# One fused attention and expert block on one core: key and value tiles 12 to 15 turned from singles into two more pairs, with the steps of the tokens' places dealt out by a table

## The chip, the cores and the metric

The kernel runs on one core of one Trainium2 chip. The metric is the device time of one execution in microseconds, as the median of several runs. A profiled execution gives its own time, its span from the first to the last instruction, and a trace of every engine.

## What is computed

The input is `x`, 2 sequences of 4096 tokens with 512 channels, in float32. The output is x + attention(xn) + ffn(xn), with xn the layer norm of x without scale.

```python
# attention, 32 heads of 16; k, v and q pass a relu, there is no softmax over tokens
qkv = relu(einsum('bnc,oc->bno', xn, qkv_weight))
vk = einsum('bnhe,bnhd->bhed', concat(v, 1), k)        # one 17 x 16 sum per head and sequence
vk_q = einsum('bhed,bnhd->bnhe', vk, q)
y = (vk_q[..., :16] / (vk_q[..., 16:] + EPS)) @ proj_weight.T + proj_bias
# ffn: encoder, 64 channels, router over 8 experts, the best 2 of them, decoder, layer norm
cont = sigmoid(xn @ enc_w + enc_b) @ s2c_w + s2c_b
probs = softmax(relu(cont @ r_w1 + r_b1) @ r_w2 + r_b2)
topw, topi = top_k(probs, 2)
moe = sum over the two experts of topw * expert(cont)
dec = sigmoid(sigmoid(moe @ c2s_w + c2s_b) @ dec_w + dec_b)
out = layernorm(dec) * ln_g + ln_b
```

## The kernel before

Every engine has a program written out by hand in its own order; the engines meet only at semaphores. All products are made in float32 quality from fp32r parts: each operand is split into a high part (a copy by ScalarE) and a low part (a subtraction by VectorE), and a product is three matmuls (high by high, low by high, high by low). There are four stages. A, `front`: 16 blocks of 512 tokens are normed, turned, stored split (`xs`) to memory, encoded and routed. B, `keyvalue`: keys, values and their sum over the tokens, and the dispatch of the tokens to experts. C, `experts`. D, `decode`. The change is in stage B, with small effects in A and on the map of the on-chip memory.

Stage B goes over 64 tiles of 128 tokens, in blocks of four tiles in the order `KV_ORDER`. Tile 0's projections are made at the end of stage A. Tiles below `PAIR0` = 16 and from `PAIR1` = 60 on are single. For a single tile n TensorE makes `project(n, "k")` (12 matmuls of 512 columns), `outer(n - 1)` (8 matmuls of 258 columns, the sum of key times value of the tile before), `beside(n)` and `project(n, "v")` (12). ScalarE takes the relu and high part of each (`kh`, `v`), and VectorE the low part (`key(n)`, `value(n)`: L1294 and L1299). The projections use three banks in turn, so each product waits (`free`) until the bank of the product three before it is read.

Tiles 16 to 59 go as 22 pairs q = 8 to 29. Two tiles by two halves of the channels make a 2 x 2 block product, and `pair` computes it with seven products of six matmuls, M1, M6, M7, M5, M2, M3, M4, in place of eight. For that it needs sums of parts of the tokens' data (`sums(q)`, four operations of VectorE on `xf`, L1345 to L1351), their high parts (`high`, ScalarE, L1118) and low parts (`low`, VectorE, L1306), and sums of parts of the weights (`ta` to `td`, made by `weight_sums` beside tiles 4 to 10, L1314 to L1325). VectorE then combines the seven products in the buffers `part0` to `part3` (`combine`, L1359). The sums of pair q + 1 are made at the start of pair q; those of the first pair after the value of tile `PAIR0 - 2`, their low parts between the key and the value of tile `PAIR0 - 1`. `xf` is an unsplit, turned copy of the tokens' data, which stage A stores for the blocks in `IN_PAIRS` (`keep`: four ScalarE copies, and one 1 MB store).

The tokens' places (which slot of which expert each token goes to) are computed by `dispatch_dve`, a generator of twenty steps of one to seven VectorE operations, called between `key(n)` and `value(n)`. Before, two steps are called beside each of the tiles 0 to 4 and 7 to 11:

```python
for n in range(PAIR0):
    key(n, bank(n, 0)[:, :])
    if n < RANK_AT or X_CNT < n:
        next(dispatch, None)
        next(dispatch, None)
```

At tile `RANK_AT` = 5 and the next one, `beside` makes two matmuls on TensorE that rank and count the tokens, with copies on ScalarE; they wait for step 9 and are waited for by step 11. Steps 19 and 20 write `idx1` and `idx2` and count up `idx_out`. GpSimd then sends the tokens' rows to their slots with 128 indirect DMAs (`scatter`, L1041), three beside each single tile from `SCATTER_AT` = 13 on and six beside each pair.

SP's queue issues all other loads in order: at the start of stage B the four weights for `ta` to `td` (L996) and `wp_raw` (L998); then for each block p the 2 MB of `xs` once block p - 2 is done (L1004), and behind it two loads of 512 KB of `xf` (L1011), each after a wait for the buffer, or for `idx_out` with the first two. `wp_raw`, the weights of the output projection, is split beside tiles 20 to 23.

Of the kernel before, what the change touches and what calls it, by code (L numbers as in the profile page):

```python
# [9 lines left out]
F32R = mybir.dt.float32r  # L10
I32 = mybir.dt.int32

P = 128
# [5 lines left out]
TT = TOK // P  # L19
# [30 lines left out]

KV_ORDER = (14, 15, 8, 9, 10, 11, 12, 13, 1, 2, 3, 4, 5, 6, 7, 0)

PAIR0, PAIR1 = 16, 60
IN_PAIRS = sorted(KV_ORDER[PAIR0 // NT:PAIR1 // NT])


# [21 lines left out]
class Memory(dict):  # L78
# [7 lines left out]
    def put(self, stages, name, shape, dt=F32):  # L86
        size = 4
        for n in shape[1:]:
            size *= n
        step = 512 if size >= 512 else 32  # L90
        size = (size + 31) // 32 * 32
        taken = sorted((a, b) for a, b, s in self.placed if set(s) & set(stages))
        at = (self.floor + step - 1) // step * step
        for a, b in taken:
            if at + size <= a:
                break
            at = max(at, (b + step - 1) // step * step)
        assert at + size <= self.nc.sbuf_usable_end, (name, at + size)
        self.placed.append((at, at + size, stages))
        self[name] = self.nc.alloc_sbuf_tensor_at(name, list(shape), dt, offset=at)  # L100
        return at

    def split(self, stages, name, shape):

        self.put(stages, name + "_h", shape, F32R)
        at = self.put(stages, name + "_l", shape, F32R)
        self[name + "_raw"] = self.nc.alloc_sbuf_tensor_at(name + "_raw", list(shape), F32, offset=at)
# [19 lines left out]
def place(nc):  # L127
# [64 lines left out]
        put("A", f"es{i}", [P, 2 * EH + 2], F32R)  # L192


    split("BbeC", "wp", [P, KC, DIM])
    for n in ("kh", "kl"):
        put("Bbe", n, [P, 2, DIM], F32R)
    put("Bbe", "v", [P, 2, KC, VROW], F32R)
    for n in "abcd":
        split("Bb", "t" + n, [P, 2, DIM])  # L200
    put("b", "ss", [P, 2, 4, 2, P], F32R)
    for i in range(4):
        put("b", f"part{i}", [P, DIM])
    for i in range(2):
        put("b", f"xf{i}", [P, KC, 2 * P])
    put("BbeC", "total", [P, KC, VW])
    put("BbeC", "mask", [P, HG, HD])
    for n in ("num", "numm"):
# [565 lines left out]

RANK_AT, CLOSE_AT = 5, TT // 2
SCATTER_AT = 13

W_T = KC + 1 + 2 * KC  # L780
W_WP = W_T + 4
# [168 lines left out]
def keyvalue(nc, d, T, S, both):  # L950
# [3 lines left out]
    with ExitStack() as ctx:  # L954
# [38 lines left out]
        @block.sync  # L993
        def _(sp):
            for n, k, c in (("ta", 0, 0), ("tb", 1, 0), ("tc", 1, 2), ("td", 0, 2)):
                sp.dma_start(T[n + "_raw"][:, :, :], d["wkv"][k].rearrange("p (c n) -> p c n", c=KC)[:, c:c + 2, :])\  # L996
                    .then_inc(S["w_in3"], 16)
            sp.dma_start(T["wp_raw"][:, :, :], d["wqp"][1].rearrange("p (c n) -> p c n", c=KC)).then_inc(S["w_in0"], 16)  # L998
            for p in range(2, NB):
                if p - 2 < PAIR0 // NT:  # L1000
                    sp.wait_ge(S["v_done"], (p - 2) * NT + NT)
                else:
                    sp.wait_ge(S["mul_done"], product_done(2 * (p - 2) + 1, M4))
                sp.dma_start(f32(xs[p % 2][:, :, :, :]), d["xs"][KV_ORDER[p]]).then_inc(S[f"xsb_in{p % 2}"], 16)  # L1004
                if PAIR0 // NT <= p < PAIR1 // NT:
                    for q in (2 * p, 2 * p + 1):
                        if q < Q0 + 2:
                            sp.wait_ge(S["idx_out"], 2)
                        else:
                            sp.wait_ge(S["sl_out"], split_done(q - 2, S4))  # L1010
                        sp.dma_start(xf[q % 2][:, :, :], d["xf"][KV_ORDER[p]][:, :, q % 2 * 2 * P:(q % 2 + 1) * 2 * P])\  # L1011
                            .then_inc(S[f"xf_in{q % 2}"], 16)
            for t in range(4):
                sp.wait_ge(S[f"slot_in{t}"], 16 * 2 * TT // 4)
            sp.wait_ge(S["eidx_out"], 1)
            sp.wait_ge(S["mul_done"], product_done(Q1 - 1, M4))
            sp.wait_ge(S["kl_out"], PAIR1)
            sp.wait_ge(S["vl_out"], PAIR1)
            load_slots(sp, d, T, S, 0)
            load_expert(sp, d, T, S, 0)  # L1020
            sp.wait_ge(S["gt_in0"], 16)
            sp.wait_ge(S["part_in0"], 48)

        @block.gpsimd
        def _(pool):
            pool.memset(T["sc0"][:, 0:32, :], 0.0).then_inc(S["b_consts"], 1)
            pool.memset(T["sc1"][:, 0:32, :], 0.0).then_inc(S["b_consts"], 1)
            pool.memset(T["mask"][:, :, :], 1.0).then_inc(S["b_consts"], 1)
            pool.wait_ge(S["b_consts"], 3)
            pool.affine_select(out=T["mask"][:, :, :], in_=T["mask"][:, :, :], compare_op=ALU.is_ge, fill=0.0, base=0,  # L1030
                               pattern=[[-HD, HG], [0, HD]], channel_multiplier=1).then_inc(S["b_consts"], 1)
            pool.wait_ge(S["b_consts"], 4)
            pool.affine_select(out=T["mask"][:, :, :], in_=T["mask"][:, :, :], compare_op=ALU.is_ge, fill=0.0, base=HD - 1,
                               pattern=[[HD, HG], [0, HD]], channel_multiplier=-1).then_inc(S["b_consts"], 1)
            sent = 0

            def scatter(count):
                nonlocal sent
                for k in range(sent, min(sent + count, 2 * TT)):
                    t, second = divmod(k, 2)  # L1040
                    pool.indirect_dma_start(  # L1041
                        d["slots"][:, :],
                        bass.IndirectOffsetOnAxis(ap=T["idx2" if second else "idx1"][:, t:t + 1], axis=0),
                        T["ctok"][:, t, :], None).then_inc(S[f"slot_in{t % 4}"], 16)
                    sent += 1

            def beside(n):
                pool.wait_ge(S["kl_out"], n + 1)
                scatter(1)
                pool.wait_ge(S["vl_out"], n + 1)  # L1050
                scatter(2)

            pool.wait_ge(S["idx_out"], 2)
            for n in range(SCATTER_AT, PAIR0):
                beside(n)
            for q in range(Q0, Q1):
                for u in (U3, K_EVEN, K_ODD):
                    pool.wait_ge(S["post_out"], sum_done(q, u))
                    scatter(2)
            for n in range(PAIR1, TT):  # L1060
                beside(n)
            for t in range(4):
                pool.wait_ge(S[f"slot_in{t}"], 16 * 2 * TT // 4)
# [6 lines left out]
        def _(act):  # L1070
# [49 lines left out]
            def pair(q):  # L1120
                n = 2 * q
                act.wait_ge(S["mul_done"], product_done(q, M1))
                if q == Q0:
                    act.wait_ge(S["idx_out"], 2)
                else:
                    act.wait_ge(S["kl_out"], n - 1)
                act.activation(part[0][:, :], pair_bank(q, M1)[:, :], ACT.Copy).then_inc(S["m1_out"], 1)
                if q + 1 < Q1:
                    act.wait_ge(S["mul_done"], product_done(q, M6))
                    high(q + 1, S2)  # L1130
                    act.wait_ge(S["mul_done"], product_done(q, M7))
                    high(q + 1, S3)
                if n == HALF:
                    totals(0)
                act.wait_ge(S["outer_done"], n)
                act.wait_ge(S["post_out"], sum_done(q, V_ODD))
                value(n + 1, part[3][:, :])
                if q + 1 < Q1:
                    act.wait_ge(S["mul_done"], product_done(q, M5))
                    high(q + 1, S1)  # L1140
                act.wait_ge(S["post_out"], sum_done(q, K_EVEN))
                key(n, part[0][:, :])
                act.wait_ge(S["post_out"], sum_done(q, V_EVEN))
                value(n, part[1][:, :])
                if q + 1 < Q1:
                    act.wait_ge(S["mul_done"], product_done(q, M3))
                    high(q + 1, S4)
                act.wait_ge(S["post_out"], sum_done(q, K_ODD))
                key(n + 1, part[2][:, :])
                beside(n)  # L1150
                beside(n + 1)
# [139 lines left out]
        def _(dve):  # L1291
# [106 lines left out]
            dispatch = dispatch_dve(dve, T, S)  # L1398
            for n in range(PAIR0):
                key(n, bank(n, 0)[:, :])  # L1400
                if n < RANK_AT or X_CNT < n:
                    next(dispatch, None)
                    next(dispatch, None)
                if n == PAIR0 - 1:
                    for s in range(4):
                        low(Q0, s)
                value(n, bank(n, 1)[:, :], n)
                weight_sums(n)
                if n == PAIR0 - 2:
                    sums(Q0)  # L1410
# [786 lines left out]
```

## Time and profile before

| | |
|---|---|
| median of 3 runs | 1877.35 us (1875.84 to 1878.33) |
| profiled execution | 1876.23 us, span 1874.2 us |
| TensorE (PE) | 1840.9 us busy, 98% of the span |
| VectorE (DVE) | 1240.3 us, 66% |
| ScalarE (ACT) | 815.0 us, 43% |
| GpSimd (POOL) | 412.1 us, 22% |
| mean granted clock of TensorE | 0.997 |

Stage A ends at about 477 us, stage B runs to about 872 us. Times in the rows are microseconds from the start of the span, if not marked ns. PE stands for TensorE's matmuls, PEld for its weight loads, DVE, ACT, POOL and SP for the other engines; L1299 is line 1299 of the kernel before. A matmul's shown duration overlaps the next one's, so its pace is read from the starts. A row with x4 holds four instructions. The bracket at the end of a row is the time in which the engine was idle before it, and what ended that.

### The profile page before, as it was taken

To read this page: it belongs to the slowest core of one execution; us is meant where nothing else is said; L and a number is where in the kernel's file an instruction comes from. 1 tells how busy PE (TensorE), PEld (TensorE's weight loads), DVE (VectorE), ACT (ScalarE), POOL (GpSimd) and SP (SyncE) were. 2 spreads that over 40 slices of the span, in tenths; PEclk is the share of its full clock that TensorE was granted. 3 is DMA by queue.
4 is the path that set the end of the run, shared out by engine and by line. 5 is a ranking of instruction groups with operands and counts; after the bars stand their busy time and mean duration, and the time that the engine had idled before them with its cause. 6 is when DMAs were issued, how large, how long until landed. Compare 5 with 4: busy or idle time off the path is not lost. (4 is left out here: it accounts for less than half of the span.)

```text
span 1874.2 us, 25339 instructions
## 1 busy us (share of the span) xinstructions
PE 1840.9 (98%) x8792; PEld 1524.1 (81%) x8792; DVE 1240.3 (66%) x2344; ACT 815.0 (43%) x1407; POOL 412.1 (22%) x467
## 2 busy tenths in 40 slices
PE   7999999999999999999999999999999999999998
PEld 5888888888788888887888788888888888888886
DVE  6555565564565888884898755666666666666666
ACT  4555545554222444433787523333333333333333
POOL 2000000000003555530110243222222222333330
PEclk9999999999999999999999999999999999999999
DMA  6652524533314444432788521222222222222211
GB/s 219 240 197 120 197 94 182 204 142 132 119 56 147 152 152 152 152 123 89 228 251 267 166 79 53 89 96 95 95 96 95 96 95 89 81 85 85 96 51 68
DMA packets 105149, 244.70 MB, mean 131 GB/s; under 512 B 30576, under 2 KB 52928, under 8 KB 97472
## 3 DMA queue, kind: packets, MB, share of 16 engines
q1 hardware_dynamic: 96752, 234.53, 35.3%
q0 software_dynamic: 8272, 8.57, 1.7%
q8 instruction: 71, 1.16, 0.2%
q14 instruction: 54, 0.44, 0.1%
HBM read 160.47 MB, written 82.58 MB: 130 GB/s over the span
## 5 line engine op out<-in xcount | busy, mean ns | idle before, releaser
L649 DVE TENSOR_TENSOR spl<-sp_t,sph 128x512 fp32r<-128x512 f32 x128 | 88.6, 692 | 195.1 <-ACT sph L449 195.1
L111 PE MATMUL AB_E<-xs,enc_h 128*128 128x512 f32 x512 | 207.3, 405 | 1.2 <-DVE xs L637 1.1
L1913 PE MATMUL D_D<-dec_h,rateh 128*128 128x512 f32 x512 | 200.4, 391 | 2.2 <-DVE ratel L2021 1.2
L113 PE MATMUL AB_E<-xs,enc_h 128*128 128x512 f32 x512 | 200.3, 391 | 0.0
L112 PE MATMUL AB_E<-xs,enc_l 128*128 128x512 f32 x512 | 199.9, 390 | 0.0
L1914 PE MATMUL D_D<-dec_l,rateh 128*128 128x512 f32 x512 | 199.9, 390 | 0.0
L1915 PE MATMUL D_D<-dec_h,ratel 128*128 128x512 f32 x512 | 199.4, 389 | 0.0
L445 ACT ACTIVATE sp_t<-AB_E,cols 128x512 f32<-128x512 f32 x128 | 88.2, 689 | 203.4 <-PE AB_E L113 200.7
L1041 POOL DMA_INDIRECT slots_scratch<-ctok,idx x128 | 131.4, 1027 | 202.9 <-DVE part L1359 85.6
L1756 POOL DMA_INDIRECT ga<-eo_scratch,idx x64 | 66.4, 1037 | 485.2 <-DVE ratel L2021 466.1
L1812 ACT ACTIVATE rate<-D_Y,cols 128x512 f32<-128x512 f32 x128 | 87.9, 687 | 116.7 <-PE D_Y L1894 116.7
L2021 DVE TENSOR_TENSOR ratel<-rate,rateh 128x512 fp32r<-128x512 f32 x128 | 88.0, 687 | 62.8 <-ACT rateh L1820 62.8
L1913 PEld LDWEIGHTS D_D<-dec_h,rateh 128*128 128x128 f32 x512 | 96.1, 188 | 24.3 <-DVE ratel L2021 2.1
L111 PEld LDWEIGHTS AB_E<-xs,enc_h 128*128 128x128 f32 x512 | 96.5, 188 | 23.0 <-DVE xs L637 5.7
L113 PEld LDWEIGHTS AB_E<-xs,enc_h 128*128 128x128 f32 x512 | 96.3, 188 | 21.1
L1915 PEld LDWEIGHTS D_D<-dec_h,ratel 128*128 128x128 f32 x512 | 96.1, 188 | 20.9
L1914 PEld LDWEIGHTS D_D<-dec_l,rateh 128*128 128x128 f32 x512 | 96.1, 188 | 20.4
L112 PEld LDWEIGHTS AB_E<-xs,enc_l 128*128 128x128 f32 x512 | 96.7, 189 | 17.6
L1763 POOL TENSOR_TENSOR xd<-xd,bias 128x512 f32<-128x512 f32 x64 | 82.6, 1293 | 31.5 <-ACT q L1794 17.0
L390 POOL TENSOR_TENSOR ve<-mv,eps 128x4 f32<-128x4 f32 x15 | 3.0, 199 | 382.3 <-DVE mv L624 382.3
L1663 DVE SCALAR_TENSOR_TENSOR hidl<-C_H,hidh 128x512 fp32r<-128x512 f32 x117 | 80.0, 684 | 5.6 <-ACT hidh L1541 1.3
L1820 ACT ACTIVATE rateh<-rate 128x512 fp32r<-128x512 f32 x128 | 81.0, 633 | 4.1
(421 smaller groups left out, 4750.1 us busy)
## 6 DMA issues: line engine op xcount, KB each, us to landing
xs_scratch<-xs SPq DMA_DIRECT2D x16, 2048.0 KB, 8.8
xsd<-xs_scratch SPq DMA_DIRECT2D x15, 2048.0 KB, 7.8
xs<-xs_scratch SPq DMA_DIRECT2D x14, 2048.0 KB
wt<-ew_scratch SPq DMA_DIRECT2D x39, 513.0 KB, 3.8
xd<-in_x SPq DMA_DIRECT2D x16, 1024.0 KB, 5.5
out_y<-out SPq DMA_DIRECT2D x64, 256.0 KB, 2.0
x<-in_x SPq DMA_DIRECT2D x15, 1024.0 KB, 5.7
xf_scratch<-xt SPq DMA_DIRECT2D x11, 1024.0 KB, 8.4
```

Source lines behind the costliest of these rows:

```text
L111: pe.matmul(out, w_hi, x_hi, start=start, stop=False)
L112: pe.matmul(out, w_lo, x_hi, start=False, stop=False)
L113: return pe.matmul(out, w_hi, x_lo, start=False, stop=stop)
L445: act.activation(T["sp_t"][:, m % 2, :], bE[m % 2][:, :], ACT.Tanh, bias=T["enc_b"][:, m:m + 1], scale=0.5).then_inc(S["sp_out"], 1)
L649: dve.tensor_tensor(T["spl"][:, n % 3, :], T["sp_t"][:, m % 2, :], f32(T["sph"][:, n % 3, :]), ALU.subtract)\
L1041: pool.indirect_dma_start(d["slots"][:, :], bass.IndirectOffsetOnAxis(ap=T["idx2" if second else "idx1"][:, t:t + 1], axis=0), T["ctok"][: ...
L1763: pool.tensor_tensor(x[i % 3][:, t, :], x[i % 3][:, t, :], T["bias"][:, :], ALU.add).then_inc(S["xb_out"], 1)
L1812: act.activation(rate[:, k % 2, :], bY[:, :], ACT.Tanh, bias=T["c2s_b"][:, k:k + 1], scale=0.5)\
L1913: pe.matmul(bD[t][:, :], rateh[:, n % 3, o], T["dec_h"][:, k, :], start=(k == 0), stop=False)
L1914: pe.matmul(bD[t][:, :], rateh[:, n % 3, o], T["dec_l"][:, k, :], start=False, stop=False)
L1915: m = pe.matmul(bD[t][:, :], ratel[:, n % 3, o], T["dec_h"][:, k, :], start=False, stop=(k == HC - 1))
L2021: dve.tensor_tensor(ratel[:, n % 3, :], rate[:, k % 2, :], f32(rateh[:, n % 3, :]), ALU.subtract)\
```

## The change

`PAIR0` becomes 12: tiles 12 to 15 are two more pairs, 24 in all. Block 9 joins `IN_PAIRS`. The dispatch has to be over earlier, so its twenty steps are called by the table `PLACE_STEPS`, three at most beside one tile, ending at tile 10; the ranking matmuls are at tiles 4 and 5. `sums` of the first pair stand after the value of tile 10, the low parts beside tile 11. In the memory map `ss`, `xf`, `part2` and `part3` are now alive in all of stage B beside the dispatch's tiles, and `wp` in its later part alone; therefore `wp_raw` is loaded later, ahead of the `xf` load of the third pair, after `idx_out`. The scatters all stand beside pairs. Two waits for `idx_out` (SP before the first two `xf` loads, ScalarE in the first pair) are gone.

```diff
-PAIR0, PAIR1 = 16, 60
+PAIR0, PAIR1 = 12, 60
...
-    split("BbeC", "wp", [P, KC, DIM])
+    split("beC", "wp", [P, KC, DIM])
...
-    put("b", "ss", [P, 2, 4, 2, P], F32R)
+    put("Bb", "ss", [P, 2, 4, 2, P], F32R)
     for i in range(4):
-        put("b", f"part{i}", [P, DIM])
+        put("Bb" if i > 1 else "b", f"part{i}", [P, DIM])
     for i in range(2):
-        put("b", f"xf{i}", [P, KC, 2 * P])
+        put("Bb", f"xf{i}", [P, KC, 2 * P])
...
-RANK_AT, CLOSE_AT = 5, TT // 2
-SCATTER_AT = 13
+RANK_AT, CLOSE_AT = 4, TT // 2
+
+PLACE_STEPS = (2, 2, 3, 3, 0, 0, 3, 2, 2, 2, 1, 0)
...
-            sp.dma_start(T["wp_raw"][:, :, :], d["wqp"][1].rearrange("p (c n) -> p c n", c=KC)).then_inc(S["w_in0"], 16)
...
                     for q in (2 * p, 2 * p + 1):
-                        if q < Q0 + 2:
+                        if q >= Q0 + 2:
+                            sp.wait_ge(S["sl_out"], split_done(q - 2, S4))
+                        if q == Q0 + 2:
                             sp.wait_ge(S["idx_out"], 2)
-                        else:
-                            sp.wait_ge(S["sl_out"], split_done(q - 2, S4))
+                            sp.dma_start(T["wp_raw"][:, :, :], d["wqp"][1].rearrange("p (c n) -> p c n", c=KC))\
+                                .then_inc(S["w_in0"], 16)
...
             pool.wait_ge(S["idx_out"], 2)
-            for n in range(SCATTER_AT, PAIR0):
-                beside(n)
...
                 act.wait_ge(S["mul_done"], product_done(q, M1))
-                if q == Q0:
-                    act.wait_ge(S["idx_out"], 2)
-                else:
+                if q > Q0:
                     act.wait_ge(S["kl_out"], n - 1)
...
                 key(n, bank(n, 0)[:, :])
-                if n < RANK_AT or X_CNT < n:
-                    next(dispatch, None)
+                for _ in range(PLACE_STEPS[n]):
                     next(dispatch, None)
```

## Rows read from the trace of the kernel before

**Rows 1.** Waits of TensorE, 477 to 890 us: total, times, longest.

```profile
PE A_L L568 <- DVE rhh L665: 1.5, 1, 1.5
...
PE B_A L1208 <- DVE v L1299: 1.4, 2, 0.9
```

**Rows 2.** Windows, columns: window, its us, then busy us (instructions) by engine, granted clock, DMA.

```profile
494.16:587.25 93.09, 93.09 (x464) 79.10 (x463) 50.05 (x81) 22.86 (x38) 6.57 (x7) 1.00 0.27 99
599.75:840.80 241.05, 240.92 (x1218) 204.24 (x1218) 208.98 (x397) 96.22 (x196) 118.46 (x115) 1.00 0.41 145
```

**Rows 3.** Timeline of ScalarE: start us, us, line, what; in brackets the idle time before it.

```profile
564.49 0.60 ACT L1101 ACTIVATE kh<-AB_E 128x512 fp32r<-128x512 f32 x1 [2.12 <-PE AB_E L286]
...
570.91 0.60 ACT L1101 ACTIVATE kh<-B_KV 128x512 fp32r<-128x512 f32 x1 [2.12 <-PE B_KV L286]
...
599.62 0.58 ACT L1127 ACTIVATE part<-AB_E 128x512 f32<-128x512 f32 x1
...
611.10 0.58 ACT L1127 ACTIVATE part<-AB_E 128x512 f32<-128x512 f32 x1
```

**Rows 4.** Timeline of VectorE, tiles 0 to 3.

```profile
492.29 0.69 DVE L1299 SCALAR_TENSOR_TENSOR v<-AB_E,v 128x512 fp32r<-128x512 f32 x1
...
501.07 0.68 DVE L880 TENSOR_REDUCE s<-pos 128x64 f32<-128x512 f32 x1
...
503.23 0.69 DVE L886 TENSOR_REDUCE m<-prob 128x64 f32<-128x512 f32 x1
504.23 0.69 DVE L1299 SCALAR_TENSOR_TENSOR v<-B_KV,v 128x512 fp32r<-128x512 f32 x1 [0.31 <-ACT v L1104]
...
507.49 0.68 DVE L877 TENSOR_TENSOR scr<-prob,m 128x512 f32<-128x512 f32 x1
...
508.93 0.69 DVE L880 TENSOR_REDUCE s<-pos 128x64 f32<-128x512 f32 x1
```

**Rows 5.** Timeline of TensorE, outer products of tiles 0 and 2.

```profile
493.13 0.36 PE L1208 MATMUL B_A<-v,kh 128*128 128x258 f32 x1 [0.86 <-DVE v L1299]
...
506.05 0.28 PE L1208 MATMUL B_A<-v,kh 128*128 128x258 f32 x1
```

**Rows 6.** Timeline of VectorE, tile 10 and the first pairs.

```profile
557.22 1.22 DVE L1325 TENSOR_TENSOR td_l<-td_raw,td_h 128x1024 fp32r<-128x1024 f32 x1
...
586.25 1.49 DVE L1306 TENSOR_TENSOR ss<-xf,ss 128x256 fp32r<-128x256 f32 x4
588.08 0.69 DVE L1299 SCALAR_TENSOR_TENSOR v<-AB_E,v 128x512 fp32r<-128x512 f32 x1 [0.34 <-ACT v L1104]
...
600.69 0.42 DVE L1345 TENSOR_TENSOR xf<-xf 128x256 f32<-128x256 f32 x1
```

**Rows 7.** Timeline of TensorE, first and second pair.

```profile
588.62 0.39 PE L944 MATMUL AB_E<-tc_h,ss 128*128 128x512 f32 x1
...
589.98 0.39 PE L944 MATMUL AB_E<-tb_h,ss 128*128 128x512 f32 x1
...
605.15 0.39 PE L944 MATMUL AB_E<-wk_h,xs 128*128 128x512 f32 x1
```

**Rows 8.** Timeline of SP's DMA issues.

```profile
487.64 0.36 SPq L996 DMA_DIRECT2D ta_raw<-in_wkv  x1
489.46 0.75 SPq L998 DMA_DIRECT2D wp_raw<-in_wqp  x1
...
587.45 0.33 SPq L1004 DMA_DIRECT2D xs<-xs_scratch  x1
```

**Rows 9.** Window of 596 to 597 us, columns as in rows 2.

```profile
596.00:597.00 1.00, 1.00 (x6) 0.84 (x5) 1.00 (x3) 0.32 (x1) 0.07 (x1) 1.00 0.09 32
```

**Rows 10.** DMA issues of 484 to 502 us: count, KB, us to landing.

```profile
wp_raw<-in_wqp SPq DMA_DIRECT2D x1, 1024.0 KB, 9.7
```

**Rows 11.** Window of one encoder block, columns as in rows 2.

```profile
288.00:316.00 28.00, 28.00 (x137) 23.24 (x136) 16.35 (x35) 15.78 (x27) 1.21 (x2) 1.00 0.38 147
```

**Rows 12.** Window of the stage's start, columns as in rows 2.

```profile
488.00:492.00 4.00, 4.00 (x12) 2.99 (x11) 3.24 (x8) 1.36 (x3) 1.12 (x4) 0.60 0.74 196
```

## The prediction

> **What bounds the kernel now.** I read the waits of TensorE first, then the windows of the key and value stage, then the timelines of its engines. From 477 to 890 us the first list names only waits at the two ends of the stage, such as 1.5 us for the last logits of the stage before, and 1.4 us in two pieces for a `v` of VectorE [rows 1]. Between 494.16 and 587.25 TensorE is busy for the whole 93.09 us, and from 599.75 to 840.80 for 240.92 of 241.05 [rows 2]. So TensorE sets the end. VectorE is busy 50.05 of 93.09 us beside single tiles, but 208.98 of 241.05 beside pairs, which is 1.5 us of idle time for each pair [rows 2]. VectorE has the least to spare, and the question of this change is whether it is ever late.
>
> **What the two new pairs save.** The pace is read from ScalarE, which follows TensorE: the drain of a key tile comes at 564.49 and again at 570.91, so a single tile lasts 6.42 us and two last 12.84; the copy of a pair's first product comes at 599.62 and at 611.10, so a pair lasts 11.48 us [rows 3]. The difference is 1.36 us. By the code it is six matmuls (42 in a pair's seven products, 48 in two tiles' four projections; the outer products stay), 0.227 us apart each. Tiles 12 to 15 become two pairs: 2 x 1.36 = 2.72 us less on TensorE. All of it is on the path, since TensorE does not pause in either form.
>
> **What the table adds.** The twenty steps lie on VectorE between `key(n)` and `value(n)`. Two steps a tile were covered. The tiles of three are 2, 3 and 6, with up to five small operations a step in them.
> Tile 2 gets L880, L881, L884, L886 and then L877, L878. The first three take 501.07 to 503.23, or 2.16 us; L886 is one more of the same size, 2.16 / 3 = 0.72; the last two take 507.49 to 508.93, or 1.44 [rows 4]. That is 4.32 us. They start at 501.07, so `value(2)` starts at 505.39 in place of 504.23 and ends 0.69 later, at 506.08. TensorE wants it for the outer product at 506.05 [rows 5]. A `v` that ended at 492.98 let TensorE begin at 493.13 [rows 4, 5], so 0.15 comes on top: TensorE begins at 506.23, **0.18 us late**. I take 0.2; the bounds are 0 (one operation a little shorter) and 0.4 (weights loaded again after the stop).
> The room in a tile is then 506.05 - 0.15 - 0.69 - 501.07 = 4.14 us. Tile 3 has five operations of 0.7 us or less and four small ones, some 3.2 us by the same pitches; tile 6 three additions, 2.1; tiles 8 and 9 about 3.0 each; tile 10 1.6. All are inside. The count products move one tile forward together with the steps that feed them, so their distance stays.
>
> **The handover to pairs.** Before, tile 14 had only the sums for the first pair after its value. Now this is tile 10, which also has the last split of `td`, 1.22 us [rows 6]. So everything behind it on VectorE comes up to 1.22 us later: key 11, the four low parts, value 11. Of the old tile 15 the low parts were done 0.34 us before its value at 588.08 [rows 6], which is 587.74; with 1.22 on top the value starts at 588.96 and ends at 589.65, and with 0.15 it is there at 589.80. TensorE needs that bank for the third product at 589.98, and the first low part, done by 586.67 [rows 6] and with 1.22 on top by 587.89, for the second at 588.62 [rows 7]. Room is left in both, 0.2 us in the narrower one. I cost it at 0, with 1.2 us as the other bound: the whole delay, if the cover were gone. The lateness is gone after a pair or so, by the 1.5 us of idle time.
>
> **The loads.** The 1 MB load of `wp_raw` leaves the start of the stage, where nobody waited for it, and now stands on SP's queue between the 2 MB of `xs` for tiles 16 to 19 and the first 512 KB of `xf` in a reused buffer. In the rows of before that place is the issue at 587.45 [rows 8], and the transfers behind it had died down by 596 to 597 [rows 9]: 2.62 MB in 9 us. One MB more, at that pace, is 3.6 us: landing at about 599.6 to 600. The sums that need it start at 600.69 [rows 6], so it is hidden, by 0.7 us or more. The slowest comparable row: `wp_raw` itself was issued at 489.46 and landed 9.7 us later, when the first of the 3.15 MB had been issued at 487.64 [rows 8, 10]: 11.5 us, 270 GB/s. By that 3.67 MB take 13.6 us and land at 601.1, 0.4 us late. Even that costs TensorE nothing: the sums only hold back the combine that frees the bank for the product at 605.15 [rows 7], which the combine now precedes by 2 us. `wp` itself is split from tile 20 on and has its time.
> Encoder block 9 gets four copies on ScalarE and one 1 MB store. A block that has them shows ScalarE 15.78 of 28 us busy and TensorE 28.00 of 28.00 [rows 11]. Cost 0.
> The scatters of the tokens all move beside pairs, six each, as they stand in 20 pairs now; `idx_out` no longer holds ScalarE or SP at the handover, where it was past already. Cost 0.
> A rule speaks against that. The row first: from 599.75 to 840.80, with 115 scatters on GpSimd, TensorE lost 0.13 us [rows 2]. The Trainium skill, "SBUF — State Buffer", section "Who interferes with whom", says that a VectorE instruction with two inputs in SBUF and a GpSimd instruction that reads SBUF exclude each other for a whole instruction. By the row the sum stays; by the rule taken at its worst it is the third rival below. The trace speaks for the row, at least beside today's pairs.
>
> **Sum.** -2.72 + 0.2 = -2.5 us. The profiled execution took 1876.23 us (span 1874.2 and 2.0 around it), so it would take 1873.7. It lay 1.1 under the median of the three runs shown, 1877.35; against this median the forecast is **1874.8 us**, 0.13% less. The three runs lie 2.5 us apart, so 0.2% of the time, 3.75 us, is about what can be told from no change, and the gain is under it.
>
> **Rivals.**
> - *VectorE late at the handover.* The 0.2 us of room at the third product is the narrowest in the change. If low parts and value come a whole 1.22 us late after all, the sum is -2.72 + 0.2 + 1.2 = -1.3: 1876.0. For it: so little room. Against: both covers were read from the same timeline. Chance 0.15.
> - *The `xf` load behind `wp` comes late.* It decides from 602.7 on, when 2 us of room are used up, 15.2 us after the issue (240 GB/s). To be slower than before by over 0.2% it has to eat 2.5 + 3.75 = 6.3 us. A stop of microseconds also lowers the clock: after the pause of 1.5 us at the stage's start [rows 1] the granted clock was 0.60 from 488 to 492 [rows 12], that is the level of 1.2 GHz, not of 2.4, for four fifths of it: 1.6 us lost. So 4.7 us of waiting, landing at 607.4, 184 GB/s. No row is so slow. A landing at 605 gives -2.5 + 2.3 + 1.6 = +1.4, or 1878.8; at 607.4 1881.1. Chance 0.05.
> - *Scatters and VectorE shut each other out.* Six scatters of 1.03 us (118.46 over 115 [rows 2]) taken out of VectorE's time make a pair's 9.95 us of work 16.1, so two pairs would take 32.2 in place of 25.7 for four single tiles: +6.5 us, 1883.9. It decides from 1.5 us a pair. Against: today's pairs hold 11.48 us with the same six scatters. Chance 0.03.
> - *More than the matmuls.* If the pairs' earlier start or the emptier start of the stage gave 1.3 us over the 2.72, it would be 1873.3, just over 0.2% faster. No wait in the trace is there to be removed: the loads at the start were waited for by nobody. Chance 0.07, with the runs' own scatter above all.
> The forecast has 0.70.
>
> **Range and chances.** The bounds of the costs give -2.7 to -1.1 us, so 1874.6 to 1876.2. The runs' scatter of 1.3 us to each side makes 1873.0 to 1877.5. Faster by over 0.2%: 0.07 and a part of the forecast's own by scatter, 0.15. Slower by over 0.2%: the two slow rivals where they go far enough, 0.06. Within 0.2%: 0.79.
>
> **What would show it.** Right: in the profile after, 1392 projection and product matmuls in place of 1404, two more first-product copies on ScalarE 11.48 us apart, a single wait of TensorE of about 0.2 us before the outer product of tile 2 for `v`, none at the third product of the first pair; `xf` for the third pair landed before its sums. Wrong: a wait of TensorE for VectorE in the first three pairs, a dip of the granted clock there, pairs longer than 11.48 us, or a block of the encoder over 28.1 us.

## The result and the profile after

The changed kernel takes 1873.55 us, the kernel before 1876.86 us, medians of 22 runs each. The ratio is 0.9983, with a 95% interval of 0.9977 to 0.9989: 3.2 us less (0.0017 x 1876.86), between 2.1 and 4.3. Two more series gave 0.9984 (0.9975 to 0.9993) and 0.9982 (0.9973 to 0.9991). The forecast was 2.5 us less and 1874.8 us.

First the busy time (share, instructions) on the page of the profile after, whose execution took 1874.68 us with a span of 1872.9.

```profile
PE 1838.6 (98%) x8780; PEld 1522.2 (81%) x8780; DVE 1254.9 (67%) x2374; ACT 820.8 (44%) x1421; POOL 409.2 (22%) x467
```

TensorE's instructions have gone from 8792 to 8780, twelve fewer, as counted from the code. Its waits in stage B, from 470 to 890 us (total, times, longest), answer to [rows 1]:

```profile
PE B_A L1206 <- DVE v L1297: 3.0, 2, 2.5
```

The wait for `v` has grown from 1.4 to 3.0 us, though the kernel is faster. Its pieces are found on the timelines. This is VectorE's of tile 2, which answers to [rows 4]:

```profile
506.16 0.69 DVE L879 TENSOR_TENSOR pos<-scr,w 128x512 f32<-128x512 f32 x1
506.89 0.69 DVE L1297 SCALAR_TENSOR_TENSOR v<-B_KV,v 128x512 fp32r<-128x512 f32 x1
```

And TensorE's around the outer products of tiles 0 and 2, to be held against [rows 5]:

```profile
493.29 0.55 PE L1206 MATMUL B_A<-v,kh 128*128 128x258 f32 x1 [2.45 <-DVE v L1297]
493.64 0.42 PE L1207 MATMUL B_A<-v,kl 128*128 128x258 f32 x1
...
495.14 0.63 PE L284 MATMUL AB_E<-wv_h,xs 128*128 128x512 f32 x1
...
501.12 0.28 PE L1206 MATMUL B_A<-v,kh 128*128 128x258 f32 x1
...
507.31 0.39 PE L286 MATMUL AB_E<-wk_h,xs 128*128 128x512 f32 x1
507.73 0.36 PE L1206 MATMUL B_A<-v,kh 128*128 128x258 f32 x1
...
514.22 0.28 PE L1206 MATMUL B_A<-v,kh 128*128 128x258 f32 x1
```

`value(2)` starts right behind the sixth operation, at 506.89, and ends at 507.58. TensorE's last matmul before it began at 507.31, so the next would have been due 0.227 later, at 507.54; it began at 507.73. That is the stop of tile 2: 0.19 us, where 0.18 was worked out. The first matmul after it is slower too (0.19 us to the next one, where 0.11 is usual at this place): the outer products of tiles 1, 2 and 3 start at 501.12, 507.73 and 514.22, 6.61 and 6.49 us apart where 6.42 is the rule [rows 3], so the stop costs 0.26 us in all. The list of waits leaves it out; the timeline has it.

The 2.45 us ahead of the outer product of tile 0 are another thing. TensorE waited for value 0 in the kernel before too, 0.86 us [rows 5], and the outer product began 5.46 us after the key projection of tile 1 in both (487.67 to 493.13, and 487.83 to 493.29). But before, the key projection of tile 1 ran at half pace through eight matmuls, and thus filled most of the wait; here it ran at full pace, 0.23 us a matmul, waited, and the half pace fell on the outer product (from 493.64 to 495.14 seven matmuls of 258 columns, 0.21 us each, where the next ones take 0.12) and two more matmuls. The granted clock, the third number from the end in windows of 4 us, shows the same (compare [rows 12]):

```profile
488.00:492.00 4.00, 2.84 (x12) 1.97 (x11) 3.23 (x8) 2.00 (x4) 1.28 (x5) 1.00 0.71 182
492.00:496.00 4.00, 2.71 (x11) 2.55 (x11) 3.86 (x7) 0.00 (x0) 0.00 (x0) 0.60 0.89 340
```

From the start of that key projection to the start of the next one it is 10.57 us here and was 9.24 before: 1.33 us of this one execution. Without it the span would be 2.6 us shorter and not 1.3 us; the medians are 3.3 apart. Whether the change has moved the low clock is a question for the experiments.

The handover and the pairs, ScalarE's copies of the first products and the windows of stage B:

```profile
564.89 0.60 ACT L1125 ACTIVATE part<-AB_E 128x512 f32<-128x512 f32 x1 [0.76 <-PE AB_E L947]
...
575.70 0.58 ACT L1125 ACTIVATE part<-AB_E 128x512 f32<-128x512 f32 x1
...
587.17 0.58 ACT L1125 ACTIVATE part<-B_KV 128x512 f32<-128x512 f32 x1
```

```profile
507.73:563.33 55.60, 55.60 (x279) 47.35 (x279) 35.52 (x57) 16.28 (x27) 0.00 (x0) 1.00 0.26 95
575.70:840.50 264.80, 264.70 (x1338) 224.50 (x1337) 229.45 (x437) 105.67 (x215) 127.63 (x124) 1.00 0.41 145
```

The second and third pair are 587.17 - 575.70 = 11.47 us apart, as before [rows 3]; from the first to the second it is 10.81 us in both kernels. From tile 2 to the first pair TensorE is busy 55.60 of 55.60 us, and beside the pairs 264.70 of 264.80, with 124 scatters. The transfers behind the issue of `wp_raw` had ended by 575; the last two numbers of this window are the share of the DMA engines and GB/s, as in [rows 9]:

```profile
575.00:576.00 1.00, 1.00 (x6) 0.84 (x5) 0.90 (x3) 0.84 (x2) 0.69 (x2) 1.00 0.01 2
```

The sums of the third pair started at 576.77.

**Where the time went.** The pause at the end of stage B, before the experts' first matmuls, is in both kernels, but the low clock there is not the same. First the kernel before, its outer product of tile 3, the last outer product, and the first matmuls of stage C:

```profile
512.47 0.28 PE L1208 MATMUL B_A<-v,kh 128*128 128x258 f32 x1
...
871.01 0.36 PE L1208 MATMUL B_A<-v,kh 128*128 128x258 f32 x1 [0.55 <-DVE v L1299]
...
874.21 1.11 PE L1574 MATMUL C_T<-ident,gt 128*128 128x128 f32 x4 [2.01 <-POOL gt L1504]
876.78 0.76 PE L1599 MATMUL CD_X<-ch,wt 128*128 128x512 f32 x1 [1.45 <-issue]
```

```profile
872.00:876.00 4.00, 1.32 (x6) 0.71 (x4) 0.01 (x1) 1.82 (x5) 0.40 (x1) 0.69 0.14 33
876.00:880.00 4.00, 3.22 (x10) 2.62 (x11) 2.56 (x4) 1.14 (x3) 1.37 (x1) 0.50 0.93 297
```

and the changed one:

```profile
870.04 0.36 PE L1206 MATMUL B_A<-v,kh 128*128 128x258 f32 x1 [0.55 <-DVE v L1297]
...
873.24 0.65 PE L1571 MATMUL C_T<-ident,gt 128*128 128x128 f32 x4 [2.01 <-POOL gt L1501]
875.35 0.77 PE L1596 MATMUL CD_X<-ch,wt 128*128 128x512 f32 x1 [1.45 <-issue]
```

```profile
872.00:876.00 4.00, 1.31 (x6) 0.92 (x6) 1.40 (x3) 1.09 (x3) 1.16 (x2) 0.89 0.28 55
876.00:880.00 4.00, 3.93 (x17) 3.06 (x16) 2.59 (x5) 2.57 (x5) 0.11 (x1) 0.69 1.01 348
```

The four transposes take 1.11 us before and 0.65 in the changed kernel, so the first expert matmul starts 2.57 us behind them in the one and 2.11 in the other: 0.46 us. Before, the granted clock was at its lower level for 6.8 us there (with the window of 880 to 884, at 0.96), in the changed kernel for 3.4. Cut at these places, the spans of seven profiles (the others are taken up in the next section) are, in us and in the order in which they were taken:

| stretch | before, 2 profiles | changed, 4 profiles | 22 pairs, all else changed |
|---|---|---|---|
| start of the span to the key projection of tile 1 | 487.67, 487.69 | 487.83, 488.02, 486.96, 486.91 | 487.68 |
| to the key projection of tile 2 | 9.24, 10.81 | 10.57, 10.76, 10.58, 9.26 | 10.67 |
| to the outer product of tile 3 | 15.56, 15.56 | 15.82, 15.84, 15.84, 15.84 | 15.86 |
| to the last outer product | 358.54, 358.54 | 355.82, 355.81, 355.84, 355.94 | 358.59 |
| to the first expert matmul | 5.77, 5.76 | 5.31, 5.31, 5.31, 5.30 | 5.76 |
| to the end | 997.4, 997.6 | 997.6, 997.7, 997.6, 997.9 | 997.5 |

The second line holds the low clock of the stage's start, the third the stop at tile 2 (0.26 to 0.28 us), the fourth the pairs (2.6 to 2.7 us), the fifth the low clock of the stage's end (0.46 us).

### The profile page after: what moved, and what is told of

Its sections match the earlier page's. It is cut to its first block and busy times, and to the rows that moved or that the text cites. A ratio compares the mean times of both kernels' runs of the same rounds, so it can differ in the third digit from the quotient of the medians.

```text
span 1872.9 us, 25388 instructions
## 1 busy us (share of the span) xinstructions
PE 1838.6 (98%) x8780; PEld 1522.2 (81%) x8780; DVE 1254.9 (67%) x2374; ACT 820.8 (44%) x1421; POOL 409.2 (22%) x467
## 5 line engine op out<-in xcount | busy, mean ns | idle before, releaser
L1357 DVE TENSOR_TENSOR part<-part,AB_E 128x512 f32<-128x512 f32 x112 | 75.0, 682 | 12.4 <-PE AB_E L947 8.1
```

## The experiments

**The changed kernel three more times, the kernel before once more.** The kernels are as they were. First:

> The changed kernel once more. My sum (six matmuls less in each of two pairs, 0.2 us of stop at tile 2): 2.5 us below the kernel before. Its profile is wanted for the clock at the start of stage B. If the low clock of some 3.5 us there falls by chance, its place differs between profiles (k of tile 1 in the one of before, outer product of tile 0 in the first one of after). If the change moved it, it lies behind the first outer product again, and costs 1.3 us of what the pairs save each time.

1873.72 us, ratio 0.9984 (0.9975 to 0.9993). The low clock lay behind the outer product again. The next time:

> The changed kernel a third time, beside the next one. 2.5 to 3.2 us below the kernel before. In its profile the low clock of some 3.5 us at the start of stage B may lie in the key projection of tile 1 (as in four profiles so far whose kernels are the same up to there) or behind the first outer product (as in two); if it is the place that is by chance, either is possible.

1873.51 us, ratio 0.9982; behind the outer product a third time. In two of the kernels below that are equal to it up to that place (step 5 at tile 1, VectorE later) it had lain in the key projection; in two others (more traffic, no scatters) it had lasted for 6.8 us, over the whole of that projection and into the outer product; in the kernel with 22 pairs it had lain behind. So both kernels themselves were profiled again:

> The changed kernel once more, for its profile. In all three profiles of exactly this kernel the low clock at the start of stage B lay behind the first outer product. If its place is by chance, it may lie in the key projection of tile 1 this time, and then the span is about 1.3 us shorter than with the other place. If it is a property of this kernel, it lies behind the outer product a fourth time.

> The kernel before once more, for its profile. In its first profile the low clock lay in the key projection of tile 1, where TensorE would have waited for value 0 anyway. By chance either place is possible; as a property of the kernel it lies there again.

Both changed places. TensorE's timeline and the windows of the fourth profile of the changed kernel:

```profile
488.08 0.63 PE L284 MATMUL B_KV<-wk_h,xs 128*128 128x512 f32 x1
...
492.36 0.36 PE L1206 MATMUL B_A<-v,kh 128*128 128x258 f32 x1 [0.88 <-DVE v L1297]
```

```profile
488.00:492.00 4.00, 3.48 (x10) 2.36 (x8) 3.20 (x6) 1.11 (x2) 0.43 (x2) 0.67 0.92 243
492.00:496.00 4.00, 3.64 (x20) 3.20 (x21) 3.51 (x6) 0.12 (x1) 0.00 (x0) 1.00 0.68 274
```

and of the second profile of the kernel before:

```profile
488.47 0.39 PE L284 MATMUL B_KV<-wk_h,xs 128*128 128x512 f32 x1
...
493.16 0.38 PE L1208 MATMUL B_A<-v,kh 128*128 128x258 f32 x1 [2.46 <-DVE v L1299]
```

```profile
488.00:492.00 4.00, 2.69 (x12) 1.88 (x10) 3.23 (x8) 1.87 (x4) 1.14 (x4) 1.00 0.75 195
492.00:496.00 4.00, 2.84 (x11) 2.68 (x12) 3.86 (x7) 0.00 (x0) 0.00 (x0) 0.67 1.00 372
```

From one key projection's start to the next it is 9.26 us in the one (486.91 to 496.17) and 10.81 in the other (487.69 to 498.50). So each kernel has both places, and the change is not what alone decides where the low clock lies. Like beside like, the kernel before has spans of 1874.2 (in the projection) and 1876.0 (behind), the changed one 1871.1 (in the projection), and 1872.9, 1873.4 and 1872.1 (behind): 3.1 us less in the first case and 3.2 in the second, if the three are averaged. Reckoned from the start of that projection, which leaves out what varies in stage A, it is 2.3 and 3.1.

**Twenty-two pairs, all else of the change.**

```diff
-PAIR0, PAIR1 = 12, 60
+PAIR0, PAIR1 = 12, 56
```

> The changed kernel with PAIR1 = 56: 22 pairs as before the change, from tile 12 to 55, and eight single tiles at the end. All other parts of the change stay: table, later load of wp, memory map, earlier handover. My sum: what is left is the 0.2 us of tile 2, so the kernel before plus 0.2 us. Rival (the gain comes from something other than the matmuls, such as an emptier start of the stage): it stays 0.6 us or more below the kernel before.

1877.44 us, ratio 1.0002 (0.9993 to 1.0011). The gain is gone when the two pairs are. The rival, 0.6 us or more below the kernel before, would be 0.9997 and lies inside the interval's lower part; the median speaks against it, and the interval does not shut it out. Its profile does more: in the table above, from tile 3 to the last outer product it takes 358.59 us, like the kernel before (358.54) and not like the changed one (355.8 to 355.9), and the stretches on both sides are not shorter either. TensorE has 1404 projection and product matmuls in this kernel and in the one before, 1392 in the changed one.

**The table alone, in the kernel before.**

```diff
-RANK_AT, CLOSE_AT = 5, TT // 2
+RANK_AT, CLOSE_AT = 4, TT // 2
 SCATTER_AT = 13
+PLACE_STEPS = (2, 2, 3, 3, 0, 0, 3, 2, 2, 2, 1, 0, 0, 0, 0, 0)
...
-                if n < RANK_AT or X_CNT < n:
-                    next(dispatch, None)
+                for _ in range(PLACE_STEPS[n]):
                     next(dispatch, None)
```

> The kernel before with nothing but the table of steps and the ranking one tile earlier; 22 pairs from tile 16 on. My sum: 0.2 us slower, from one stop of TensorE of 0.18 us ahead of the outer product of tile 2, and no other new wait. Rival: no stop, equal; or more stops at tiles 3, 8 and 9.

1877.52 us, ratio 1.0003 (0.9994 to 1.0012), which can't tell 0.2 us from none. The trace can: TensorE's outer products of tiles 1 to 3.

```profile
500.57 0.28 PE L1209 MATMUL B_A<-v,kh 128*128 128x258 f32 x1
...
507.18 0.36 PE L1209 MATMUL B_A<-v,kh 128*128 128x258 f32 x1
...
513.71 0.28 PE L1209 MATMUL B_A<-v,kh 128*128 128x258 f32 x1
```

The steps between outer products of single tiles are 6.42 us [rows 3]. Here it is 6.61 and then 6.53: 0.19 us of stop, and 0.11 for slower matmuls behind it. The kernel before has 6.42 in both places. The stop is the table's, and costs 0.30 us here.

**Step 5 from tile 2 to tile 1.**

```diff
-PLACE_STEPS = (2, 2, 3, 3, 0, 0, 3, 2, 2, 2, 1, 0)
+PLACE_STEPS = (2, 3, 2, 3, 0, 0, 3, 2, 2, 2, 1, 0)
```

> The changed kernel with the table (2, 3, 2, 3, 0, 0, 3, 2, 2, 2, 1, 0): step 5 goes from tile 2 to tile 1, where the value starts later after the key. My budget: neither tile is late, the wait of 0.2 us ahead of the outer product of tile 2 is gone, and no other comes. Rival: the wait moves to tile 1. Too small for the time to show.

One execution, 1872.99 us. VectorE's value of tile 2 now waits for ScalarE instead of being waited for:

```profile
503.74 0.69 DVE L1297 SCALAR_TENSOR_TENSOR v<-B_KV,v 128x512 fp32r<-128x512 f32 x1 [0.30 <-ACT v L1104]
```

The outer products of tiles 1, 2 and 3 start at 499.14, 505.56 and 511.98, 6.42 us apart, so there is no stop. Three steps are free at tile 1, because there TensorE waits for value 0 between the key's projection and the value's: in the profile before, VectorE was idle for 1.41 us ahead of value 1, and for 0.31 ahead of value 2 [rows 4].

**One step ahead of value 0.**

```diff
-RANK_AT, CLOSE_AT = 4, TT // 2
+RANK_AT, CLOSE_AT = 5, TT // 2
 
-PLACE_STEPS = (2, 2, 3, 3, 0, 0, 3, 2, 2, 2, 1, 0)
+PLACE_STEPS = (1, 2, 2, 2, 3, 0, 0, 3, 3, 2, 2, 0)
```

> The changed kernel with the table (1, 2, 2, 2, 3, 0, 0, 3, 3, 2, 2, 0) and the ranking at tiles 5 and 6: value 0 stands behind one step in place of two. By my budget of 4.14 us a tile none of its tiles is late, so the 0.2 us at tile 2 are gone. Value 0 should start some 1.9 us earlier, at about 490.3, so TensorE's wait for it (0.9 us in the profile before, 2.5 in the one after) shrinks to under 0.6. Together 1 to 2.5 us less than the changed kernel, 3.5 to 5 less than the kernel before. Rival: the pause is filled by the low clock, which comes wherever it likes, and only the 0.2 us show.

1872.07 us, ratio 0.9978 (0.9969 to 0.9987) to the kernel before. And again, beside the changed kernel:

> The kernel with one step ahead of value 0 again, for its size against the changed kernel on the same chip. The first look took away TensorE's wait for value 0 altogether (0.9 us) and the 0.2 us at tile 2. So 1.05 us less than the changed kernel where the low clock lies in the key projection of tile 1, and 2.4 us less where it lies behind it: 1 to 2.4 in the median, 3.5 to 5.5 below the kernel before. Rival: the 1.65 us of the first comparison were scatter, and less than 0.5 is left.

1872.09 us, ratio 0.9973 (0.9962 to 0.9984). The changed kernel had 1873.72 and 1873.51 in the same comparisons, so this is 1.65 and 1.4 us faster in the medians. The intervals of the ratios overlap, so the size is not settled; both comparisons point the same way, and the trace shows what it comes from: VectorE, then TensorE, of the first profile.

```profile
488.98 0.69 DVE L866 TENSOR_TENSOR prob<-lg,s 128x512 f32<-128x512 f32 x1
489.59 0.68 DVE L1297 SCALAR_TENSOR_TENSOR v<-AB_E,v 128x512 fp32r<-128x512 f32 x1
```

```profile
487.05 0.57 PE L284 MATMUL B_KV<-wk_h,xs 128*128 128x512 f32 x1 [0.83 <-PEq L293]
...
491.46 0.28 PE L1206 MATMUL B_A<-v,kh 128*128 128x258 f32 x1
...
497.88 0.28 PE L1206 MATMUL B_A<-v,kh 128*128 128x258 f32 x1
...
504.30 0.28 PE L1206 MATMUL B_A<-v,kh 128*128 128x258 f32 x1
...
510.72 0.28 PE L1206 MATMUL B_A<-v,kh 128*128 128x258 f32 x1
```

Value 0 starts at 489.59, 2.54 us after the key projection of tile 1 (4.62 in the changed kernel), and TensorE no longer waits for it: the outer product follows the key projection at 491.46, though that has run at low clock. The next three outer products are 6.42 us apart, so no tile of this table is late. From that key projection to the next one it is 8.11 us here and 8.13 in the profile of the second series. Of the kernels tried it has the lowest time.

**More traffic ahead of the third pair's data.**

```diff
                             sp.dma_start(T["wp_raw"][:, :, :], d["wqp"][1].rearrange("p (c n) -> p c n", c=KC))\
                                 .then_inc(S["w_in0"], 16)
+                            sp.dma_start(d["more"], d["xs"][0]).then_inc(S["w_in0"], 16)
...
-                    act.wait_ge(S["w_in0"], 32)
+                    act.wait_ge(S["w_in0"], 48)
...
+    d["more"] = nc.dram_tensor("more_scratch", [P, 2, KC, BLK], F32).ap()
```

> The changed kernel with one more transfer of 2 MB (memory to memory, used by nobody) behind the load of wp and ahead of the xf load of the third pair. My account of the loads: the xf load landed some 2.3 us ahead of its sums, and the sums may be 2 us late before TensorE is. At 350 to 400 GB/s 2 MB take 5.2 to 6 us, so TensorE should wait 1 to 2 us in the second pair, on VectorE. Rival: the transfers share the queues so that the xf load is hardly held up, and no wait comes.

One execution, 1878.14 us. VectorE's first sum of the third pair, then TensorE's product that waited, then the clock:

```profile
579.90 0.43 DVE L1344 TENSOR_TENSOR xf<-xf 128x256 f32<-128x256 f32 x1 [4.06 <-DMA xf<-xf_scratch]
```

```profile
582.36 0.60 PE L945 MATMUL B_KV<-wk_h,xs 128*128 128x512 f32 x1 [1.98 <-DVE part L1358]
...
588.17 0.39 PE L945 MATMUL B_KV<-wk_h,xs 128*128 128x512 f32 x1
```

```profile
582.00:584.00 2.00, 1.64 (x4) 1.30 (x5) 1.90 (x5) 0.21 (x1) 0.63 (x1) 0.65 0.00 0
584.00:588.00 4.00, 4.00 (x15) 3.23 (x14) 3.54 (x7) 1.83 (x4) 2.45 (x3) 0.75 0.05 16
```

The sums came 4.1 us late, TensorE waited for 2.0 of it (so 2.1 us of lateness are free, where 2 were worked out), and then the granted clock was 0.65 and 0.75 in the next six microseconds, which is its lower level for 3.4 of them. The pair took 588.17 - 572.81 = 15.36 us, 3.9 more than 11.48: 2.0 of waiting and 1.9 of clock.

**VectorE later at the handover.**

```diff
                 if n == PAIR0 - 2:
+                    for i in range(2):
+                        dve.tensor_tensor(part[2 + i][:, :], f32(T["tb_h"][:, 0, :]), f32(T["ta_h"][:, 0, :]), ALU.subtract)
```

> The changed kernel with two subtractions of 128x512 more on VectorE (results used by nobody) after the last weight split and ahead of the sums of the first pair: 1.2 to 1.4 us. In the profile after, value 11 is there 0.42 us before TensorE needs its bank for the third product of the first pair. So TensorE should wait 0.8 to 1.0 us there, and nowhere else, and the execution is longer by about that. Rival: the room is greater than it looks, since another wait ended last, and nothing changes.

One execution, 1874.12 us. TensorE's products of the first pair:

```profile
561.08 0.39 PE L945 MATMUL AB_E<-wk_h,xs 128*128 128x512 f32 x1
...
562.98 0.47 PE L945 MATMUL AB_E<-tc_h,ss 128*128 128x512 f32 x1 [0.38 <-DVE ss L1304]
...
564.50 0.50 PE L945 MATMUL B_KV<-tb_h,ss 128*128 128x512 f32 x1
...
566.97 0.40 PE L945 MATMUL AB_E<-ta_h,ss 128*128 128x512 f32 x1
```

From the first product to the fourth it is 5.89 us (561.08 to 566.97), in the changed kernel 5.03 (563.33 to 568.36). So the size is right, 0.86 us. The place is not, since the forecast had the whole wait at the third product and nowhere else: 0.54 of it come ahead of the second product, which waits for the first low part, and only the rest at and behind the third. The smallest room was at the third, but what waits first takes most of the delay.

**No scatters.** The loop that issues them is empty, and so are the waits for them; the expert part works on slots of zeros.

> The changed kernel without the 128 indirect DMAs that bring the tokens' rows to their slots; the slots stay zero, so the expert part computes on zeros. If scatters and VectorE shut each other out, VectorE's operations beside pairs, or its idle time of 1.5 us a pair, change by some 6 us a pair. By the row they do not: pairs 11.48 us, sums 0.42 us each, as with scatters.

One execution, 1873.95 us. Windows of the same stretch of both kernels, changed kernel first:

```profile
600.00:830.00 230.00, 229.90 (x1161) 194.74 (x1160) 201.15 (x384) 92.84 (x189) 114.59 (x111) 1.00 0.43 151
```

```profile
600.00:830.00 230.00, 229.90 (x1159) 194.85 (x1158) 200.24 (x384) 93.47 (x190) 0.00 (x0) 1.00 0.38 135
```

VectorE is busy 201.15 us with 111 scatters and 200.24 without, for 384 instructions each, TensorE 229.90 in both. These are single profiles. The copies of the first products are 11.48 us apart here as well (585.93 and 597.41).

## Why the prediction was right

- **What bounds the kernel, and the pairs' saving (-2.72 us): right.** 1392 against 1404 matmuls, pairs at 11.47 us, single tiles at 6.42; with 22 pairs and all else of the change the gain was gone. From the outer product of tile 3 to the last one the profiles differ by 2.72 us (358.54 and 355.82), the very term of the sum.
- **The stop at tile 2 (0.18, taken as 0.2): right in place and length, a little small in price.** 0.19 us in the changed kernel and with the table alone, none with the table changed; with the slower matmuls behind it it cost 0.26 to 0.30 us, inside the bounds of 0 and 0.4, which were set for just that. The other tiles show no stop.
- **The handover (cost 0, room 0.2 us at the third product): right.** The value of tile 11 started at 564.80 and was there 0.42 us before it was needed, since the low parts took 1.42 us in place of the assumed 1.49 and the last split pushed by its pace of 1.13 and not by 1.22. The first rival, 0.15, did not happen; a further delay of that size, added to VectorE, cost 0.86 us where the rival had 1.2.
- **The load behind `wp` (hidden): right.** In the changed kernel the transfers that began with the issue at 563.52 had died down by 575, and the sums started at 576.77; the room before TensorE waits and the price of the low clock (1.6 forecast, 1.9 measured) were as worked out.
- **The encoder's block 9 (cost 0): right.** From 120 to 288 us ScalarE is busy 94.18 us in the changed kernel and 92.36 in the one before, TensorE for all 168.00 us in both.
- **Scatters and VectorE: no cost, as the row said.** VectorE was busy for 0.9 us more in 230 with 111 scatters, and TensorE lost nothing. By the rule of the Trainium skill, "SBUF — State Buffer", section "Who interferes with whom", VectorE operations with both inputs in SBUF and a GpSimd instruction that reads SBUF exclude each other; taken at its worst it would have been 6 us a pair, and no run shows that. Whether an indirect DMA that GpSimd only issues is such a read was not tested.
- **The sum.** Forecast 2.5 us, measured 3.2 with an interval of 2.1 to 4.3. The 0.7 us between are inside the interval, and most of them have a place, though not one that the prediction had. The low clock at the end of stage B cost 0.46 us less in all four profiles of the changed kernel than in both of the kernel before; the prediction has no term for it. And the time outside the span was 1.7 to 1.8 us in the changed kernel's runs and 1.9 in those of the kernel before (means of 44 and of 50 runs), where the prediction carried over 2.0. Neither comes from the two pairs as such: the kernel with 22 pairs and all else of the change has 1.8 us outside its span, and the kernels with step 5 at tile 1 and with one step ahead of value 0 have 24 pairs too, and 2.56 and 2.57 us from the transposes to the first expert matmul, like the kernel before (2.34 in a second profile of the latter). So the terms were right by their mechanism, and that the total came so close, with these two left out, is in part luck. Why the low clock was shorter there stays open.
- **The low clock at the start of stage B** could have misled [rows 12]: I took it as something that follows a pause and lies where it lay. It comes in every profile, but not in one place, and costs 1.3 to 1.6 us more behind the outer product than in the key projection. A single pair of spans (1874.2 and 1872.9) would have said that half of the gain was lost. That the change always puts it there is refuted; the reason of either place was not found.
- **Not seen:** the wait for value 0 was in [rows 5] with its 0.86 us, caused by the same steps that the table deals out. I read the table for what it adds and not for what it could have taken away.

## What to carry to other kernels

When work is dealt out beside tiles, work out for each tile the time between what its slot follows and what waits behind it, and compare with the sum of the pieces; here that gave a stop of 0.18 us where 0.19 was measured, and the same sum found the better table. Look at the first tile apart from the others, since its steps had a wait behind them that was already there. And before a change of a few microseconds is read from two spans, look at each pause whether the low clock lies in the same place and lasts as long in both.

## What was not expected of the hardware

At the start of stage B, after TensorE's pauses of 1.5 and 0.8 us, the granted clock is at its lower level in all 14 profiles, but not always right away, and not always for as long. In seven it lay within the key projection of tile 1, and began anywhere from the first to the sixth of its twelve matmuls. In five it lay behind the first outer product, with twelve matmuls at full pace and a second wait of 2.5 us before it. In these twelve it lasted about 3.4 us; in the other two (more traffic, no scatters) 6.8 us, from 487 to 494, over the projection and into the outer product. The six profiles of the two kernels themselves have the windows of 488 to 492 at 0.60 and 0.67 in two cases and those of 492 to 496 at 0.60, 0.68, 0.57 and 0.67 in four. At the end of stage B, after a pause of 2.0 us, it was again 3.4 or 6.8 us. Why it takes one place or length or the other stays open.

Where a wait for another engine follows, a low clock ahead of it costs little or nothing: the outer product of tile 0 began 5.46 us after the key projection in both first profiles, whether that had run at half pace or not, and with 6.8 us of low clock the stretch to the next key projection took 9.49 us, against 9.24 with 3.4 us inside the projection and 10.57 with 3.4 us behind it.
